# Layer 0's attention from the last query chunk to the first, with another order of its events

## The diff under test

The query chunks are taken in the order 3, 2, 1, 0. The front handles tokens in the order 3, 0, 1, 2 and its eight results in the order query 3, keys 3, 0, 1, 2, query 2, 1, 0; the last three are split on VectorE inside the attention. The splits' parts lie in the buffer of the probabilities, one place for each result, so that no split waits for a store; the first exponential waits for all stores instead. ScalarE takes over the middle part's copy for the first five. `Plan.merge` has a new model: TensorE can be in one of three modes (rows, columns, full array), a change of mode waits until the array is idle and costs 100 ns, and the choice between max units, scores and products goes by how long VectorE and ScalarE are supplied. Each job's max units go by key chunk. Layer 1's parts follow the new order of the chunks.

```diff
-    FR, RR, PR = 4, 2, 4
-    rest = core.sb("p0_rest", [P, RR, CH])
-    parts = core.sb("p0_parts", [P, PR, 3, CH], BF16)
+    FR, RR = 4, 2
+    flat, rest = core.sb("p0_flat", [P, FR, CH]), core.sb("p0_rest", [P, RR, CH])
...
+        for place, n in enumerate(TOKENS):
+            if place % 2 == y:
+                queue.dma_start(*x_chunks[n]).then_inc(x_landed[n], 16)
+            if place == 1:
+                for dst, src in first_weights[y::2]:
+                    queue.dma_start(dst, src).then_inc(first_landed, 16)
...
+        for u in range(LATE):
+            write(u)
+            if u:
+                stage(u - 1)
+        stage(LATE - 1)
+        for u in range(LATE, U):
+            write(u)
+            stage(u)
...
+        statistics(0)
         normalise(0)
+        statistics(1)
         normalise(1)
+        subtract_high(dve, 0)
+        subtract_high(dve, 1)
+        subtract_middle(dve, 0)
+        subtract_middle(dve, 1)
+        bounds_of_weights()
+        statistics(2)
+        subtract_high(dve, 2)
+        normalise(2)
+        subtract_middle(dve, 2)
         dve.wait_ge(landed, OTHERS)
-        dve.tensor_scalar(biask[:], bias[:, 1:2], SM_SCALE, None, ALU.mult).then_inc(kb, 1)
-        statistics(NC - 1)
-        for n in range(2, NC):
-            normalise(n)
-        dve.wait_ge(w_landed, WEIGHTS)
-        dve.tensor_reduce(sums[:, 0:G], w_fc[:], AX.X, ALU.add, apply_absolute_value=True)
-        ch.then(dve.tensor_reduce(sums[:, G:G + 1], w_proj[:], AX.X, ALU.add, apply_absolute_value=True))
-        dve.tensor_scalar(scale[:, 0:G], sums[:, 0:G], 1.0 / P, 1e-5, ALU.mult, ALU.max)
-        ch.then(dve.tensor_scalar(scale[:, G:], sums[:, G:], 1.0 / F0, 1e-5, ALU.mult, ALU.max))
-        ch.then(dve.tensor_scalar(bound[:, 0, :], scale[:], 0.5, None, ALU.mult))
-        dve.tensor_scalar(bound[:, 1, :], scale[:], -0.5, None, ALU.mult).then_inc(bounds, 1)
+        dve.wait_ge(ones_set, 1)
+        value_unit(0)
...
+    def split_late(u):
+        def split_unit(dve):
+            subtract_high(dve, u)
+            dve.wait_ge(rested, u + 1)
+            dve.tensor_copy(parts[:, u, 1, :], rest[:, u % RR, :]).then_inc(middle, 1)
+            subtract_middle(dve, u)
+        return split_unit
...
+class Clock:
+    COLUMN, NARROW, LAND, SWITCH, SEEN = 1 / 2.4, 4, 205, 100, 54
+    ACT_OP, ACT_COLUMN, ACT_TAIL = 50, 1 / 1.2, 120
+    DVE_OP, DVE_COLUMN, DVE_TAIL = 64, 1 / 0.96, 90
+    MAXIMA, LOADED, CLEAR, SQUARE, RECIPROCAL = 900, 2400, 700, 1500, 250
+    WHOLE = {"turn": (60, P), "norm": (220, P), "flip": (900, CH), "proj": (900, CH), "fc": (1700, CH), "pr": (900, CH),
+             "sums": (3800, P), "applied": (500, P), "turned": (120, OWN), "output": (450, OWN)}
...
+        def choices():
+            now, idle = clock.issue, clock.idle()
+            in_rows = now if clock.mode == "rows" else idle
+            at = {}
...
+                at["product"] = max(idle, exped[(m + 1) * SB - 1], moved[n - 1] if m == k_first[n] else 0)
...
+            at = choices()
+            idle = clock.idle()
+            soon = min(at.values())
+            now = {what for what, when in at.items() if when <= max(soon, idle) + self.NEAR}
+            begin = max(clock.issue, soon)
+            dve_left, act_left = clock.dve - begin, clock.act - begin
+            take = None
+            if "special" in now:
+                take = "special"
+            elif "scores" in now and (before == "product" or before == "scores" and s % 2):
+                take = "scores"
...
+                if "max" in at and before != "max" and end - clock.dve > self.STARVED and at["max"] - begin < self.PATIENCE:
+                    take = "max"
+                elif "scores" in at and end - clock.act > self.ACT_STARVED and at["scores"] - begin < self.ACT_PATIENCE:
+                    take = "scores"
+                else:
+                    take = "product"
...
+ORDER = (3, 2, 1, 0)
+TOKENS = (3, 0, 1, 2)
+PROJECTED = ((0, 3), (1, 3), (1, 0), (1, 1), (1, 2), (0, 2), (0, 1), (0, 0))
...
-               for i in range(TC) for kc in range(cq + 1)
+               for kc in (cq, *range(cq)) for i in range(TC)
                for prs in (((0, 1),) if kc == cq and 2 * P * (i + 1) <= CH else ((0,), (1,)))] for cq in range(NC)],
-             [[(t, max(0, t - TC * cq) * P, P if t >= TC * cq else 0) for t in range(TC * (cq + 1))] for cq in range(NC)], 0.12,
-             network=[unit for n in range(NC)
-                     for unit in (*[("up", n, g) for g in range(F0 // P)], *[("down", n, i) for i in range(TC)])])
-OWN_PLAN = Plan(OWN,
+             [[(t, max(0, t - TC * cq) * P, P if t >= TC * cq else 0) for t in range(TC * (cq + 1))] for cq in range(NC)],
+             {("q", 3): 0, ("k", 3): 3000, ("k", 0): 9000, ("k", 1): 15000, ("k", 2): 21000,
+              ("q", 2): 35000, ("q", 1): 45000, ("q", 0): 55000, "fc": 8000, "pr": 16000},
...
+OWN_PLAN = Plan(OWN, (0,),
                 [[((pr,), i, kc, CH, 0 if kc >= 2 * i else None)
-                  for i in range(OT) for pr in range(2) for kc in range(2 * (i + 1))]],
-                [[(t, t * OK, OK) for t in range(T)]], 0.6,
+                  for kc in ORDER for i in reversed(range(OT)) if kc < 2 * (i + 1) for pr in range(2)]],
+                [[(t, t * OK, OK) for t in range(T)]],
+                {("q", 0): 0, ("k", 3): 0, ("k", 2): 0, ("k", 1): 0, ("k", 0): 3000},
...
+        early = {units.index(("proj", n, None)) for n in ORDER[:Norms.EARLY]}
+        aside_after = events.index(("unit", max(plan.turn[len(jobs) - 1], *early)))
...
+                    if n in between:
+                        between[n](dve)
...
-        return slice(n * TC, min((n + 1) * TC, self.ALL))
+        return slice(ORDER[n] * TC, (ORDER[n] + 1) * TC) if n < NC else slice(T, self.ALL)
...
+            probs = w0.sb("a0_probs", [P, RING, 2, 2, CH])
+            parts = probs[:].rearrange("p k h m q -> p (k h m q)").bitcast(BF16)[:, 0:len(PROJECTED) * 3 * CH].rearrange(
+                "p (u r q) -> p u r q", u=len(PROJECTED), r=3)
...
+                      between={7 * (i + 1): split for i, split in enumerate(late)})
```

More of the change, by code:

```diff
@@ L215, in gpsimd @@
             for out, side, op in ((tern[:, y], 0, ALU.is_gt), (low[:], 1, ALU.is_lt)):
-                for g in range(G):
-                    one = bound[:, side, g:g + 1] if y == 0 else bound[:, side, G:]
-                    last = pool.tensor_scalar(out[:, g], w[y][:, g], one, None, op)
+                if y == 0:
+                    for g in range(G):
+                        last = pool.tensor_scalar(out[:, g], w[y][:, g], bound[:, side, g:g + 1], None, op)
+                else:
+                    last = pool.tensor_scalar(out, w[y], bound[:, side, G:], None, op)
                 ch.then(last)
@@ L231, in gpsimd, with subtract_high, subtract_middle, statistics @@
         pool.wait_ge(biased, 1)
+    def subtract_high(dve, u):
+        dve.wait_ge(moved, u + 1)
+        dve.wait_ge(high, u + 1)
+        if u >= RR:
+            dve.wait_ge(split, u - RR + 1)
+        dve.tensor_tensor(rest[:, u % RR, :], flat[:, u % FR, :], parts[:, u, 0, :], ALU.subtract).then_inc(rested, 1)
+    def subtract_middle(dve, u):
+        dve.wait_ge(middle, u + 1)
+        dve.tensor_tensor(parts[:, u, 2, :], rest[:, u % RR, :], parts[:, u, 1, :], ALU.subtract).then_inc(split, 1)
     def vector(dve):
         ch = Chain(dve, chain)
-        def statistics(n):
-            tiles = range(n * TC, (n + 1) * TC)
+        def statistics(place):
+            n = TOKENS[place]
             dve.wait_ge(x_landed[n], 16)
-            for t in tiles:
+            for t in tiles_of(n):
                 last = dve.bn_stats(st[:, t, :], x[:, t, :])
             ch.then(last)
-            for t in tiles:
+            for t in tiles_of(n):
                 last = dve.bn_aggr(mv[:, t, :], st[:, t, :])
@@ L269, in value_unit, with bounds_of_weights @@
                               ).then_inc(v_moved, 1)
-        for n in range(NC - 1):
-            statistics(n)
+        def bounds_of_weights():
+            dve.wait_ge(w_landed, WEIGHTS)
+            dve.tensor_reduce(sums[:, 0:G], w_fc[:], AX.X, ALU.add, apply_absolute_value=True)
+            ch.then(dve.tensor_reduce(sums[:, G:G + 1], w_proj[:], AX.X, ALU.add, apply_absolute_value=True))
+            dve.tensor_scalar(scale[:, 0:G], sums[:, 0:G], 1.0 / P, 1e-5, ALU.mult, ALU.max)
+            ch.then(dve.tensor_scalar(scale[:, G:], sums[:, G:], 1.0 / F0, 1e-5, ALU.mult, ALU.max))
+            ch.then(dve.tensor_scalar(bound[:, 0, :], scale[:], 0.5, None, ALU.mult))
+            dve.tensor_scalar(bound[:, 1, :], scale[:], -0.5, None, ALU.mult).then_inc(bounds, 1)
@@ L306, in transposes, with projection @@
             ins.then_inc(transposed, 1)
[L308 to L320, removed]
+        def projection(u):
+            y, n = PROJECTED[u]
+            pe.wait_ge(cols_moved, TOKENS.index(n) + 1)
```

(193 more changed lines are left out.)

343 lines of the change are left out of this document (130 added, 213 removed).

## The computation

```python
xn = layernorm(x)                                   # x: 1 x 2048 x 128, float32
x = x + attention0(xn) + ffn0(xn)                   # the part that the change is about
xn = layernorm(x)
x = x + linear_attention1(xn) + ffn1(xn)            # ffn1: causal attention, then mixture of experts

def attention0(x):                                  # 16 heads of 8
    q, k, v = split(x @ Wqkv + bqkv)
    scores = einsum('bthd,bshd->bhts', q, k / sqrt(8)) + causal_mask
    return (softmax(scores) @ v) @ Wout + bout

def ffn0(x):                                        # ternary weights, 128 -> 512 -> 128
    h = bitlinear(x, w_fc) + gate * (x @ v.T @ fast_b.T @ u.T)
    return bitlinear(relu(h) ** 2, w_proj)
```

## Where the time went without the edit

| what | value |
|---|---|
| median of 3 runs | 755.55 us (755.28 to 758.59) |
| the profiled execution | 761.25 us, span of its slowest core 759.5 us |
| TensorE busy (matmul) | 641.8 us, 84% |
| VectorE busy | 511.5 us, 67% |
| ScalarE busy | 412.3 us, 54% |
| GpSimd busy | 111.8 us, 15% |
| mean granted TensorE clock, slowest core | 0.843 |

### Its profile

How to read it: one execution, slowest core, us unless ns; L and a number is a source line. 1 busy time by engine, 2 the same in 40 slices (tenths; PEclk the granted TensorE clock), 3 DMA queues, 4 the chain that set the end, 5 groups by cost and what they waited for, 6 DMA issues and landing times. The chain is left out here.

```text
span 759.5 us, 12828 instructions; the slowest of 8 cores (740.4 to 759.5 us)
## 1 busy us (share of the span) xinstructions
PE 641.8 (84%) x5042; PEld 274.4 (36%) x5042; DVE 511.5 (67%) x809; ACT 412.3 (54%) x925; POOL 111.8 (15%) x142
## 2 busy tenths in 40 slices
PE   3544999899999999999999999889698579999498
PEld 1322445233342323224222222200276124565287
DVE  6773667888888788888888879340296686661154
ACT  2402553767747677784877767665334114545332
POOL 1962223101130100103010000100113100000000
PEclk9956768999999999999999989755587657885689
DMA  4998000000000000000000000000069600000250
GB/s 120 223 264 204 2 2 1 2 2 1 1 2 2 2 2 1 1 1 2 1 1 2 0 2 1 1 1 0 4 195 216 158 1 2 3 1 2 75 180 8
DMA packets 38179, 32.10 MB, mean 42 GB/s; under 512 B 7492, under 2 KB 37332, under 8 KB 37860
## 3 DMA queue, kind: packets, MB, share of 16 engines
q1 hardware_dynamic: 36312, 30.36, 15.9%
q10 hardware_dynamic: 1808, 0.93, 0.5%
HBM read 21.17 MB, written 9.96 MB: 41 GB/s over the span
## 5 line engine op out<-in xcount | busy, mean ns | idle before, releaser
L855 DVE TENSOR_REDUCE a_part_max<-psum 128x2 f32<-128x1024 f32 (+2 forms) x336 | 379.3, 1170 | 86.6 <-PE psum L674 53.6
L790 ACT ACTIVATE a_probs<-psum 128x512 f32<-128x512 f32 (+8 forms) x768 | 334.4, 518 | 176.0 <-PE psum L722 110.2
L722 PE MATMUL psum<-qs,ks 50*128 50x512 bf16 (+3 forms) x640 | 167.4, 380 | 38.1 <-ACT a_probs L790 26.3
L744 PE MATMUL psum<-a_probs,values 128*9 128x512 f32 (+15 forms) x1792 | 194.6, 515 | 2.5 <-POOL a_probs L822 2.1
L665 PE MATMUL psum<-ks,qs 48*128 48x512 bf16 (+3 forms) x640 | 132.3, 366 | 18.7 <-DVE values L266 14.2
L722 PEld LDWEIGHTS psum<-qs,ks 50*128 50x128 bf16 x640 | 45.3, 96 | 171.1 <-ACT a_probs L790 145.5
L822 POOL TENSOR_SCALAR_AFFINE_SELECT a_probs<-a_probs 128x512 f32<-128x512 f32 x64 | 40.8, 637 | 375.1 <-ACT a_probs L790 375.1
L665 PEld LDWEIGHTS psum<-ks,qs 48*128 48x128 bf16 x640 | 35.4, 95 | 110.3 <-issue 56.5
L884 DVE RECIPROCAL a_rden<-psum 128x16 f32<-128x16 f32 (+1 forms) x20 | 4.9, 246 | 68.6 <-PE psum L685 68.5
L744 PEld LDWEIGHTS psum<-a_probs,values 128*9 128x9 f32 x1792 | 27.7, 90 | 47.2 <-issue 27.0
L674 PE MATMUL psum<-future,rows 64*128 64x128 bf16 (+1 forms) x384 | 40.5, 251 | 0.0
(11 more groups left out here) (204 smaller groups left out, 541.1 us busy)
## 6 DMA issues: line engine op xcount, KB each, us to landing
ks<-parts SPq DMA_DIRECT2D x16, 384.0 KB, 8.1
parts<-p_parts SPq DMA_DIRECT2D x8, 384.0 KB, 7.9
qs<-parts SPq DMA_DIRECT2D x8, 384.0 KB, 7.6
parts<-p_parts SPq DMA_DIRECT2D x8, 256.0 KB, 8.4
tables<-in_tables SPq DMA_DIRECT2D x1, 2048.0 KB, 10.2
parts<-parts SPq DMA_DIRECT2D x4, 384.0 KB, 4.5
moe_raw<-in_wg SPq DMA_DIRECT2D x8, 192.0 KB, 4.8
moe_raw<-in_wu SPq DMA_DIRECT2D x8, 192.0 KB, 5.0
```

The costliest lines, as they stand in the source:

```text
L722: ins = pe.matmul(bank[:, m, skip:W], ks[rows(half, True), 2 * j + pr, t * P:(t + 1) * P], qs[rows(half, True), cq, 2 * j + pr, skip:W], s ...
L744: ins = pe.matmul(ps[32 * g:32 * g + D + 1, O0, skip:W], values[:, t, HQ * j + g, :], probs[:, k % RING, g % 2, g // 2, skip:W], start=(t ...
L790: act.activation(probs[:, k % RING, half, prs[0]:prs[-1] + 1, skip:W], ps[:, bank_of(b), :].rearrange("p (h q) -> p h q", h=HB)[:, :, skip:W],
L855: dve.tensor_reduce(part_max[:, b, :, kc].rearrange("p (h m i) -> p h m i", h=2, m=2)[:, :, prs[0]:prs[-1] + 1, i], ps[:, bank:bank + 2, 0 ...
```

## Timing with the edit

Faster: a run takes 5.9% less time than it did.

The changed kernel takes 711.56 us (median of 4 runs, 709.96 to 712.41) against 755.41 us before: a ratio of 0.9412, 95% interval 0.9376 to 0.9448, or 44 us. The forecast was 738 us, with a range down to 716. In the changed kernel's page, L858 are the score matmuls, L880 the products, L801 the score tiles for the maxima, L994 the maxima, L929 the exponentials, L891 and L897 the feed-forward matmuls (before: L722, L744, L665, L855, L790, L755, L761). In some executions the cores of one die show a lower granted clock and the program takes longer: such runs are left out of the times and ratios here, but the profiled execution of the kernel before (761.25 us, 6 us above the median) is one of them, with a median span of 752.5 us at a mean clock of 0.864 on one die and 741.7 us at 0.879 on the other.

A forecast was written before the change was run, and what follows sets the result against it. TensorE was taken to bound layer 0's attention, with gains from low-clock stretches and waits: 13 - 8 + 5 + 7 = 17 us, so 755.5 to 738 us. The range was 716 to 757 us, 8 times in 10.

The forecast's parts named there:

- The middle: Layer 0's attention: score matmuls waited 22.0 us for ScalarE to free banks; a hand-over-aware order saves a third, 7 us.
- The three terms of the chunk order: Layer 0's beginning gains 5 us, its short last job 13 us, and layer 1's exposed early normalisations cost 8 us.
- the open normalisations of layer 1: Layer 1's early normalisations, hidden in idle VectorE before, lie exposed behind a short last job: 8 us lost.
- The start: Layer 0's beginning: first-job maxima fill the staging wait, halving the 10 us low-clock cost from 80 to 120 us: 5 us.
- The end: Layer 0's last job: four key tiles instead of sixteen give back 13 us of half-clock work; layer 1's exposed normalisations cost 8.
- 948 ns for a product: Layer 0's long last job, at clock 0.50: a product was said to take 948 ns there.
- The rival: From 100 to 450 us TensorE is fed worse and its clock falls, costing 20 us: 765 us; slower by over 0.5%: 0.15.

## Looking back

### Why the prediction was wrong

The direction was right and the size wrong: 17 us were forecast, 44 measured.

The main cause of the outcome: TensorE bounds layer 0's attention, and from 120 to 440 us it now carries 13% more of the attention's work (maxima and exponentials 462.6 to 524.9 us busy). Two halves make this, and they need each other. The new order of events alone, in the old order of chunks, gave 755.2 to 740.9 us; the new order of chunks with its front alone gave 755.2 to 746.8 us; both gave 711.6 us.

- The middle: score matmuls waited 22.0 us for ScalarE to free their banks in PSUM, and a better order of events was to take away a third, 7 us. This is the term that failed. The new order of events alone was worth 14 us, twice that. With only the event order taken back the kernel took 746.8 us, so in the new order of chunks it is worth 35 us. From 120 to 440 us the wait for banks went from 16.9 to 2.0 us, 15 us by itself, and not by a third. The forecast also read the gain from one row of waits; TensorE's idle time in that stretch was 24 us and is 6 us now.
- The three terms of the chunk order, 5 us at the start, 13 us back at the end and 8 us lost there to the open normalisations of layer 1, sum to 10 us. Alone, the new order of chunks gave 8.4 us: for that half by itself the sum was near, but not its parts.
- The start: the maxima of the first job were to fill the wait for the staged results and halve what the low clock costs, 5 us gained. In the attention itself the start gains nothing. By 120 us the median core has done 58.0 us of maxima and exponentials instead of 64.1, and with the new order of chunks alone 50.5 us. The clock from 80 to 120 us was read from the slowest core, where it was 0.73 and is 0.83; by the median of the eight cores it was 0.93 and is 0.83. What does fill the wait for the staged results is feed-forward matmuls: of 27 places of them in the steady part, 16 went to the start and 11 behind 440 us. Spread out again they cost 15 us (728.0 us). With the earlier order of events they had left the steady part too (30.5 us of them became 5.7) and the kernel was only 8 us faster, so by itself their leaving did not show as 15 us.
- The end: 13 us back from a short last job, 8 us lost, 5 net. How much of it came true isn't shown. From the end of the last maximum to the start of the last score matmul the median core took 60 us and takes 40, with the new chunks alone 44, with the new event order alone 59. But this gap doesn't measure the end by itself: with the earlier costs under the new rules it was 17 us in a kernel 5 us slower than the changed one, as the maxima were done later. With chunk 2 last (12 key tiles in the last jobs instead of 4) the kernel took 720.1 us and layer 0's last score started 7 us later, of which the gap had 2. The open normalisations are there (VectorE works on them from 473 to 482 us, after a wait of 5.35 us for ScalarE's roots), while TensorE is busy 7.16 of 10 us from 470 to 480 us; what they cost wasn't measured. The prediction's 948 ns for a product there are those of one matmul of the trace, eight of which overlap; the products of a key tile took 1.7 us each (24.0 us for 14), against 1.04 us in the middle. This didn't enter the sum.
- The rival, a TensorE fed worse in the middle, didn't come: its clock there is 0.98 against 1.00.

The second step that failed is the sum itself: the terms were added up as if the event order and the chunk order were separate. They are not: the two single effects add up to 23 us, and the measured one is 44. The rest shows in the middle. From 120 to 440 us either half alone adds some 20 us of maxima and exponentials (462.7 us by the median of the cores became 485.8 with the new chunks and 483.6 with the new event order), and both add 66 us. A likely reason is that where feed-forward products stand in the attention, or TensorE waits for banks anyway, the other improvement finds no full TensorE to fill; this reading is argued from the windows, not shown by a run of its own.

The costs that the new model knows (100 ns for a mode change, shorter hand-overs) are a small part: with the earlier costs under the new rules the kernel took 717.9 us on a chip where the kernel before took 758.4, 0.6% more than the full change. Making the earlier model put scores behind every product it could gave back about 0.75%, and making the new one put max units there lost about 0.75%, both with intervals that overlap those of the kernels they are compared with. Which of the new rules earns the rest stays open.

### What to carry to other kernels

When a wait can't be avoided at the start, look for independent work that now sits in the busy part, and size the change by the busy time that leaves the busy part, not by the waits of the start. Treat that time as an upper bound: here 30.5 us left it and spreading them again cost 15 us, and with an order of events that kept TensorE waiting for banks 25 us left it in a kernel that was 8 us faster. Size a new event order by the bounding engine's idle time in the steady part, 24 of 320 us here, and not by its largest row of waits alone. Two changes that fill the same engine need not be additive: try each alone and both, as the pair here was worth twice the sum. And read a landmark from all cores: the slowest one alone hid 7 us here, and it made a clock look higher that was lower on most of them.

### What the hardware showed

TensorE's granted clock falls to 0.50, which is 1.2 of 2.4 GHz, once the maxima of layer 0 are over, though TensorE shows hardly any idle time. Windows of the kernel before around its last maximum, which ends at 476.5 us:

```profile
460.00:470.00 10.00, 9.04 (x72) 2.25 (x64) 8.78 (x9) 7.63 (x15) 0.00 (x0) 1.00 0.00 0
470.00:480.00 10.00, 9.03 (x71) 2.39 (x74) 6.69 (x10) 7.97 (x19) 1.27 (x2) 1.00 0.01 3
480.00:490.00 10.00, 8.68 (x54) 2.71 (x46) 4.38 (x28) 6.04 (x16) 1.27 (x2) 0.70 0.01 1
490.00:500.00 10.00, 9.25 (x35) 1.04 (x36) 0.24 (x3) 6.81 (x13) 0.00 (x0) 0.50 0.01 2
```

The busy share is 0.90 before the fall and 0.93 after it, when scores and products alone are left (at half the clock these are 35 matmuls in 10 us instead of 72). The low clock lasts until the job's end at 540 us. The Trainium skill, page "TensorE: Matmul & The Clock Gate", section "What's actually happening", says that the default state is throttled and that activity releases the throttle. By that rule one could expect a TensorE that is over 90% busy at full clock. This trace agrees in that the clock goes with what TensorE does, but a busy share over 90% as the profile counts it didn't hold 1.00 here: it went with 0.50 from 490 to 500 us. What makes the difference isn't shown by these runs.
